# A four-layer network on one core: products split in place, three or four result banks, norms in place, later transposes

## What was changed

- hT has a full-size high part, h_hi; its low part, h_lo, lies in the place of hT itself. ACT and POOL split two token tiles of all features of the block at a time (in "seven" blocks the last feature tile of the first four token tiles apart), and TensorE reads the parts straight from there. The rings st and se are gone, with the copies of xT into them in layers 3 and 4: the down products read xT_hi and xT_lo.
- Down results go to three banks in "seven" blocks, four in opening ones, and two as before in layers 3 and 4. In "seven" blocks the early part of a third token tile stands ahead of the late parts.
- ACT writes the normalized rows over xres (except in layer 4 and after the state-space block, which keep xn); the copy back is gone. The transposes stand two pairs behind in TensorE's order, and the last two pairs fall into the next layer's first groups.
- The seven-scheme's gate rows are kept in hT itself, and no longer in gate_even and gate_odd.
- POOL's operations of the state-space part (atri, xsD, y_lo, the addition to xres) are cut into pieces of 256 elements per partition, the split of mix into 512s.
- Loops of PE and ACT around the down products are unrolled.

Cut to its core:

```diff
+        self.out_banks = (4, 5, 3) if self.seven else (4, 5, 6, 7) if self.opening else (4, 5)
+
+    def splits(self):
+
+        n = self.tiles
+        if not self.seven:
+            return [(q, 0, n) for q in range(NT // 2)]
+        return [(q, 0, n - 1) for q in (0, 1)] + [(q, n - 1, n) for q in (0, 1)] + [(q, 0, n) for q in (2, 3)]
+
+    def split_of(self, tile, early=False):
+
+        q = tile // 2
+        return self.split0 + q + (3 if self.seven and not early else 1)
+
+    def out_bank(self, tile):
+
+        return self.out_banks[tile % len(self.out_banks)]
...
-    hT, e = place("hT", [MAXT, T], at=region)
+    hT, _ = place("hT", [MAXT, T], at=region)
+    h_lo, e = place("h_lo", [MAXT, T], F32R, at=region)
+    h_hi, e = place("h_hi", [MAXT, T], F32R, at=e)
...
-                pool.tensor_tensor(atri[:, :, :], tri[:, :].unsqueeze(1).to_broadcast([P, 2 * NH, P]),
-                                   a.unsqueeze(2).to_broadcast([P, 2 * NH, P]), ALU.mult
-                                   ).then_inc(S["atri_done"], 1)
+                for i in range(NH):
+                    ins = pool.tensor_tensor(atri[:, 2 * i:2 * i + 2, :], tri[:, :].unsqueeze(1).to_broadcast([P, 2, P]),
+                                             a[:, 2 * i:2 * i + 2].unsqueeze(2).to_broadcast([P, 2, P]), ALU.mult)
+                ins.then_inc(S["atri_done"], 1)
...
-                pool.tensor_tensor(y_lo[:, :, :], y[:, :, :], y_hi[:, :, :].bitcast(F32), ALU.subtract
-                                   ).then_inc(S["ylo_done"], 1)
+                for i in range(0, NH, 2):
+                    ins = pool.tensor_tensor(y_lo[:, i:i + 2, :], y[:, i:i + 2, :], y_hi[:, i:i + 2, :].bitcast(F32),
+                                             ALU.subtract)
+                ins.then_inc(S["ylo_done"], 1)
...
+            def split_lo(b, i):
+
+                q, first, stop = b.splits()[i]
+                at = slice(2 * q * P, 2 * (q + 1) * P)
+                pool.wait_ge(S["split_hi"], b.split0 + i + 1)
+                pool.tensor_tensor(h_lo[:, first:stop, at], hT[:, first:stop, at],
+                                   h_hi[:, first:stop, at].bitcast(F32), ALU.subtract).then_inc(S["split_lo"], 1)
...
-                hi, lo = (se_hi, se_lo) if b.moe else (st_hi, st_lo)
-                ins = act.activation(hi[u][:, 0:KD, :], xT_hi[:, :, tok(tile)].bitcast(F32), ACT.Copy)
-                if b.moe:
-                    act.activation(lo[u][:, 0:KD, :], xT_lo[:, :, tok(tile)].bitcast(F32), ACT.Copy)
...
+            def split_hi(b, i):
+
+                q, first, stop = b.splits()[i]
+                at = slice(2 * q * P, 2 * (q + 1) * P)
+                if b.seven:
+                    made = b.units[-1].index + (i >= 2)
+                    wait(act, "odd_done", made)
+                    wait(act, "even_done", made)
                 else:
-                    ins.then_inc(S["st_hi_done"], 1)
-
-            def stage_h(b, tile, u, part=None):
-
-                wait(act, "down_mm", b.down0 + tile - (2 if b.seven else 1))
-                first, stop, name = 0, b.tiles, "st_hi_done"
-                if part is not None:
-                    made = b.units[-1].index + (part == "late")
-                    wait(act, "odd_done" if tile % 2 else "even_done", made)
-                if part == "early":
-                    stop, name = b.tiles - 1, "early_hi"
-                elif part == "late":
-                    first = b.tiles - 1
-                k = KD if b.moe else 0
-                dst = se_hi if b.layer == "E" else st_hi
-                act.activation(dst[u][:, k + first:k + stop, :], hT[:, first:stop, tok(tile)], ACT.Copy
-                               ).then_inc(S[name], 1)
-
-            def stage_hi(b, tile, u):
-                if b.attention or b.moe:
-                    stage_x(b, tile, u)
-                if not b.attention:
-                    stage_h(b, tile, u)
+                    wait(act, "h_done", b.group1 - (2 if q < 2 else 0))
+                copy(h_hi[:, first:stop, at], hT[:, first:stop, at], "split_hi")
...
-                act.activation(xn[u][:, :], src, ACT.Identity, scale=ry[:, u:u + 1], bias=shift[:, u:u + 1]
+                dst = xn[u][:, :] if b.moe else src
+                act.activation(dst, src, ACT.Identity, scale=ry[:, u:u + 1], bias=shift[:, u:u + 1]
                                ).then_inc(S["out_done" if b.moe else "xn_done"], 1)
-
-            def keep_xn(tile, u):
-
-                copy(xres[:, bass.ds(tile, 1), :], xn[u][:, :].unsqueeze(1), "xres_done")
...
-                copy(gate_even[u.bank][:, :], bank[b0][:, :], "top_done")
+                copy(of_h(u, 0), of_bank(b0), "top_done")
...
-                    dve.wait_ge(S["xres_done"], b.pending.kept0 + tile + 1)
+                    dve.wait_ge(S["xn_done"], b.pending.norm0 + tile + 1)
...
-                    turn(a.norm0 + 2 * q + u, u, 6 + u)
+                    tile = 2 * q + u
+                    j = a.norm0 + tile
+                    pe.wait_ge(S["xn_done"], j + 1)
+                    wait(pe, "xT_lo_done", j - 1)
+                    src = xn[u][:, :] if a.layer == "SSD" else xres[:, tile, :]
+                    for k in range(KD):
+                        ins = pe.transpose(bank[6 + u][:, k * P:(k + 1) * P], src[:, k * P:(k + 1) * P], ident[:, :])
+                    ins.then_inc(S["tr_mm"], 1)
...
-                group(b, g, 0, 0, 0)
+                turns = [lambda q=q: turn_pair(pending, q) for q in (NT // 2 - 2, NT // 2 - 1)]
+                early = pending is not None and not late
+                group(b, g, 0, 0, 0, turns[0] if early else None)
+                if pending is not None and late and not ssd:
+                    turns[0]()
                 if ssd:
                     finish_ssd()
                     wait(pe, "cs_done", NT - 1)
                     wait(pe, "y1_done", NT)
                 pe.wait_ge(S["w_lo1"], use(b.layer, b.first + 2 * p + 1) + 1)
-                turns = lambda: turn_pair(pending, NT // 2 - 1)
-                group(b, g + 1, 1, 1, 0, turns if pending is not None and not late else None)
+                group(b, g + 1, 1, 1, 0, turns[1] if early else None)
...
-            def down(b, tile, u, part=None):
-
+            def down(b, tile, part=None):
+
+                at = tok(tile)
                 first, n = 0, KD if b.attention else b.tiles
                 if part == "early":
                     n = b.tiles - 1
-                    pe.wait_ge(S["early_lo"], b.early0 + tile + 1)
                     wait(pe, "even_done", b.units[-1].index)
+                elif part == "late":
+                    first = b.tiles - 1
+                if b.attention:
+                    wait(pe, "xT_lo_done", b.norm0 - NT + tile + 1)
                 else:
-                    pe.wait_ge(S["st_hi_done"], b.down0 + tile + 1)
-                    pe.wait_ge(S["st_lo_done"], b.down0 + tile + 1)
-                    if part == "late":
-                        first = b.tiles - 1
-                k0 = KD if b.moe else 0
-                s_hi, s_lo = (se_hi, se_lo) if b.layer == "E" else (st_hi, st_lo)
-                slot = tile % 3 if b.seven else u
+                    pe.wait_ge(S["split_lo"], b.split_of(tile, part == "early"))
                 if b.moe:
 
                     wait(pe, "routed_done", tile - 1)
                     for k in range(KD):
-                        ins = mm3(bank[6 + u][:, :], s_hi[u][:, k, :], s_lo[u][:, k, :],
+                        ins = mm3(bank[6 + tile % 2][:, :], xT_hi[:, k, at], xT_lo[:, k, at],
                                   mix_hi[:, k, :], mix_lo[:, k, :], k == 0, k == KD - 1)
                     ins.then_inc(S["route_mm"], 1)
                 if part != "late":
-                    wait(pe, "r_done", b.down0 + tile - 1)
+                    wait(pe, "r_done", b.down0 + tile - len(b.out_banks) + 1)
+                s_hi, s_lo = (xT_hi, xT_lo) if b.attention else (h_hi, h_lo)
                 w_hi, w_lo = (mix_hi, mix_lo) if b.attention else (wd_hi, wd_lo)
                 for k in range(first, n):
-                    ins = mm3(bank[4 + u][:, :], s_hi[slot][:, k0 + k, :], s_lo[slot][:, k0 + k, :],
+                    ins = mm3(bank[b.out_bank(tile)][:, :], s_hi[:, k, at], s_lo[:, k, at],
                               w_hi[:, k, :], w_lo[:, k, :], k == 0, part != "early" and k == n - 1)
...
-                keep = b.final and not b.moe
-
-                def down_pair(p, previous):
-
-                    for u in range(2):
-                        down(b, 2 * p + u, u)
-                    if previous is not None:
-                        turn_pair(*previous)
-
+                begin = 0
                 if b.seven:
-                    down(b, 0, 0, "early")
+                    down(b, 0, "early")
                     fourth(b, former)
-                    down(b, 1, 1, "early")
-                    for u in range(2):
```

(128 more changed lines are left out.)

142 lines of the change are left out of this document (32 added, 110 removed).

## The computation

```python
# layer 1: state-space (Mamba-2) block, then gated MLP, 1792 wide
h = res + mamba2(rmsnorm(x, ln1_w), ...)
mlp = silu(h2 @ gate_w.T) * (h2 @ up_w.T) @ down_w.T      # h2 = rmsnorm(h, ln2_w)
# layer 2: gated MLP, 1376 wide (padded to 1408)
y = (silu(x @ W_gate.T) * (x @ W_up.T)) @ W_down.T
# layer 3: attention over a batch of one: the causal softmax is over one key,
# so it is x @ (wv folded into the projection), one 512x512 matrix, "mix"
# layer 4: shared relu^2 MLP, 1024 wide, plus a latent expert
shared_out = relu(x @ up_w) ** 2 @ down_w
routed_out = (x @ fc1_w @ expert_w) * sum(top2(x @ gate_w)) @ fc2_w
out = layernorm(shared_out + routed_out, ln_gamma, ln_beta)
```

## Baseline

| | before |
|---|---|
| time, median of 3 | 778.76 us (777.36 to 779.29) |
| the profiled execution's own time | 777.47 us |
| its span | 775.7 us |
| PE busy | 719.1 us (93%) |
| DVE busy | 435.9 us (56%) |
| ACT busy | 331.7 us (43%) |
| POOL busy | 340.3 us (44%) |
| mean granted TensorE clock | 0.98 |
| share of PE in the chain that ended last | 73% |
| share of DVE in it | 15% |

### Profiler output for the unedited kernel

One profiled execution on the slowest core, in us unless ns is written; L12 is line 12 of the kernel. 1 busy time (PEld: TensorE's weight loads), 2 busy tenths in 40 slices (PEclk: granted clock), 3 DMA queues, 4 the chain that ended last, 5 costly groups with the idle time before them and its releaser, 6 DMA issues.

```text
span 775.7 us, 9396 instructions
## 1 busy us (share of the span) xinstructions
PE 719.1 (93%) x3130; PEld 559.4 (72%) x3130; DVE 435.9 (56%) x831; ACT 331.7 (43%) x594; POOL 340.3 (44%) x274
## 2 busy tenths in 40 slices
PE   3899999998999999999999999999997999999991
PEld 1577745776787787878877887877875786787771
DVE  5656443798578243434458296333449783543477
ACT  2325416663233452443537332542545665324333
POOL 2200033664086765656652195677636111422341
PEclk9899999999999999999999999999999999999996
DMA  7698102000010120110210100120010002101002
GB/s 273 254 248 190 55 0 81 1 2 1 28 54 28 54 91 5 69 54 28 84 53 29 54 29 27 62 88 28 28 55 28 0 1 55 55 1 27 1 27 82
DMA packets 15690, 45.14 MB, mean 58 GB/s; under 512 B 2081, under 2 KB 2081, under 8 KB 14625
## 3 DMA queue, kind: packets, MB, share of 16 engines
q1 hardware_dynamic: 14784, 38.32, 14.5%
q0 software_dynamic: 864, 6.29, 3.9%
HBM read 42.51 MB, written 2.10 MB: 58 GB/s over the span
## 4 chain that ended last, share of the span: by engine, by line
PE 73%; DVE 15%; issue 5%; ACT 3%; POOL 1%; DMA 1%; SPq 0%; DVEq 0%; ACTq 0%; POOLq 0%
PE bank L1610 22%; PE bank L1612 21%; PE bank L1611 21%; PE bank L1707 4%; PE bank L1619 1%; DVE stat L1142 1%; DMA lat_fc<-in_fc 1%; DVE xT_lo L1180 1%; PE bank L1647 1%; DVE rest L1404 1%; DVE y L1326 1%; POOL rb L600 1%; PE bank L1655 1%; ACT xn L918 1%; DVE rest L1424 1%
## 5 line engine op out<-in xcount | busy, mean ns | idle before, releaser
L466 POOL TENSOR_TENSOR up_lo<-raw,up_hi 128x1024 fp32r<-128x1024 f32 (+1 forms) x35 | 76.2, 2179 | 189.3 <-ACT up_hi L680 189.3
L1610 PE MATMUL bank<-xT_hi,up_hi 128*128 128x512 f32 x374 | 149.2, 399 | 5.7 <-DVE xT_lo L1180 5.5
L1612 PE MATMUL bank<-xT_hi,up_lo 128*128 128x512 f32 x374 | 147.3, 394 | 0.0
L1611 PE MATMUL bank<-xT_lo,up_hi 128*128 128x512 f32 x374 | 147.3, 394 | 0.0
L593 POOL TENSOR_TENSOR st_lo<-hT,st_hi 128x512 fp32r<-128x512 f32 (+3 forms) x71 | 75.0, 1073 | 59.9 <-ACT st_hi L895 59.9
L1610 PEld LDWEIGHTS bank<-xT_hi,up_hi 128*128 128x128 f32 x374 | 71.3, 191 | 23.5 <-DVE xT_lo L1180 4.9
L1610 PE MATMUL bank<-wd_hi,st_hi 128*128 128x512 f32 x200 | 81.1, 405 | 6.1 <-POOL st_lo L593 2.9
L1612 PEld LDWEIGHTS bank<-xT_hi,up_lo 128*128 128x128 f32 x374 | 71.2, 190 | 15.2
L1611 PEld LDWEIGHTS bank<-xT_lo,up_hi 128*128 128x128 f32 x374 | 71.4, 191 | 14.8 <-issue 0.2
L1612 PE MATMUL bank<-wd_hi,st_lo 128*128 128x512 f32 x200 | 79.3, 397 | 0.0
L1611 PE MATMUL bank<-wd_lo,st_hi 128*128 128x512 f32 x200 | 79.1, 395 | 0.0
(11 more groups left out here) (230 smaller groups left out, 1536.0 us busy)
## 6 DMA issues: line engine op xcount, KB each, us to landing
raw<-in_up_M SPq DMA_DIRECT2D x14, 512.0 KB, 3.3
wps<-in_wp POOLq DMA_DIRECT2D x6, 1024.0 KB, 11.4
raw<-in_up_F SPq DMA_DIRECT2D x11, 512.0 KB, 3.3
raw<-in_down_M SPq DMA_DIRECT2D x6, 512.0 KB, 3.3
raw<-in_w_in SPq DMA_DIRECT2D x5, 512.0 KB, 7.3
raw<-in_down_F SPq DMA_DIRECT2D x5, 512.0 KB, 3.5
xres<-in_x SPq DMA_DIRECT2D x4, 512.0 KB, 7.6
wps<-in_wp SPq DMA_DIRECT2D x1, 2048.0 KB, 9.9
```

Of the source, the lines that this page charges most:

```text
L466: pool.tensor_tensor(dst, src, hi.bitcast(F32), ALU.subtract).then_inc(S[f"w_lo{slot}"], 1)
L1610: pe.matmul(out, s_hi, m_hi, start=first, stop=False, skip_group_check=onto)
L1611: pe.matmul(out, s_hi, m_lo, start=False, stop=False, skip_group_check=onto)
L1612: return pe.matmul(out, s_lo, m_hi, start=False, stop=last, skip_group_check=onto)
```

## Timing with the edit

Faster: a run takes 2.4% less time than it did.

The changed kernel takes 756.76 us (median of 4 runs, 756.41 to 757.69) and the kernel before, on the same chip, 778.06 us; the ratio is 0.9756, with a 95% interval of 0.9732 to 0.9779. The span of the profiled execution fell from 775.7 to 755.2 us.

A forecast was written before the change was run, and what follows sets the result against it. TensorE was taken to bound the kernel, busy for 719.1 of 775.7 us. Gains of 16.5 us less 3 us for new waits gave 778.8 - 13.5 = 765.3 us; likeliest 765 us, range 756 to 774.

The forecast's parts named there:

- the waits for xT_lo: TensorE's 5.5 us of waits before xT_lo, mostly at the start and in the state-space part: 1 us counted as gain.
- The splits ahead: Waits for st_lo, 2.9 us: splits of two token tiles made ahead for a block, and the third early tile, give 2.5 us.
- the banks: TensorE's 2.4 us of waits for DVE to empty a bank: a third and fourth bank give 2 us.
- The later transposes: 8.0 us wait before transposes until ACT wrote xn: two pairs later, copies back gone, down products cover it, 7 us back.
- new waits: Later bigger splits, and the last two pairs' norms in the next layer's first groups: 3 us taken off the gain.
- its way to the other side: Norm wait only moves to next layer's first groups, POOL's splits delay DVE's norm steps: 783 us; chance of slower 0.04.
- The smaller pieces on POOL: State-space stage, TensorE idle 5.5 us: cuts into 256s let small DVE steps in between POOL's operations, 1.5 us.
- The clock: Norms of layer 2, clock at 0.96 from 560 to 600 us: fewer gaps give 1.5 us.
- ACT's staging copies in layer 4: Layer 4: the staging copies of xT vanish from ACT, for another 1 us.

## Afterwards

### Why the prediction was right in its direction and 8.5 us short

The forecast was 765.3 us, from a sum of 13.5 us; measured were 756.8 us, 21.3 us less than the kernel before. That lies inside the stated range of 756 to 774 us by 0.8 us only. The direction was right, and so were most of the mechanisms in the sum, but nearly every term had the wrong size, and one, the waits for xT_lo, brought nothing.

**The main cause of the result** is that TensorE no longer waits in the five down stages inside the layers (the products of a block's hidden features with its rows of the down matrix), 8.9 us of the 20.5 us of span: they fell from 105.8 to 96.9 us together. It took two parts of the change. With result banks cut back to two in the changed kernel (and the third early tile gone with them) the five stages took 114.9 us, and the kernel 779.8 us in place of 757.1 us. With the products split one tile at a time again, banks kept, they took 100.3 us and the kernel 761.4 us. The additional banks are the larger part: they let TensorE go on while DVE, held up by POOL's large splits, empties none for some 8 us. How much of it the third early tile brings was not run alone. It stands in the three "seven" blocks only, and of the 18.0 us between 114.9 and 96.9 us, 13.5 fell in the two opening blocks, which don't have it.

**The splits ahead (2.5 us) and the banks (2 us)** were the terms that were mis-sized most: together 4.5 us, and 8.9 us measured. The terms were read from the idle time before TensorE's matmuls, 5.3 us in eleven waits, all of them in these five stages. In the spacing of the matmuls one such wait costs 0.2 to 0.3 us more than its idle time shows: a wait of 0.8 us idle put the next matmul 0.95 us late and the one behind it another 0.1 us. In the profile's rows matmuls of 512 columns last 0.39 us each and start every 0.227 us, so 0.16 us of a wait lies under the matmul before it. The Trainium skill states the overlap that this rests on in "TensorE: Matmul & The Clock Gate", Step-by-step: what each phase is for: the drain of one matmul overlaps the fill of the next; the 0.39 and 0.227 us agree. The two terms were also summed as if independent. They are not: with two banks the splits ahead cost 9 us against the kernel before, in an execution that was 3.8 us longer than the median of its kernel.

**The later transposes (7 us)** gave 5.6 us by themselves: with the transposes one pair behind again the kernel took 762.7 us in place of 757.1 us, 2.8 us more at each of the ends of layers 1 and 2. Against the kernel before only 4.5 us were left, all at layer 2's, because the rest of the change made the norms later. At the end of layer 1 the stage took 73.5 us before, 76.3 us with the transposes one pair behind, and 73.5 us in the changed kernel: the later place just gives back what the rest costs, 2.8 us, near the 3 us that the forecast took off for new waits. The reason of that loss was for the most part another than the forecast's: DVE's first addition of the last block now starts 8.4 us after the block's first down product, where it started after 6.3 us, because nine more matmuls, the early part of the third token tile, stand ahead of it (9 x 0.227 = 2.0 us). In the run with two banks, which lacks that tile, it was 6.7 us at layer 1. The first additions at the end of layer 2, in the kernel before (stage from 574.30 us) and in the changed one (from 561.38 us):

```profile
580.64 0.69 DVE L1516 TENSOR_TENSOR xres<-xres,bank 128x512 f32<-128x512 f32 x1 [2.06 <-PE bank L1612]
```

```profile
569.74 0.69 DVE L1449 TENSOR_TENSOR xres<-xres,bank 128x512 f32<-128x512 f32 x1 [4.07 <-PE bank L1549]
```

No run leaves the tile out at the layer ends alone. The rest of the loss is what the forecast had named as its way to the other side, POOL's operations holding up the norm's small steps. At the end of layer 1 one step stands for 2.0 us beside a split of 2.4 us. At the end of layer 2 POOL's splits and its split of mix stand in a row and hold four steps for 1.2 us each. With the split of mix held back those steps took 0.16 us, the wait before that pair's transposes was gone, and the time turned up in the next pairs: 756.6 us. The 783 us given for that way did not come, and six or seven steps of 2.3 us on 765.3 us would make 779 to 781 us. Its other half, a wait moved into the next layer's first groups, came as 0.8 us in layer 2.

**The waits for xT_lo (1 us)**, most of them at the start and in the state-space part, did not shrink: 5.5 us before, 6.2 us after, the new 0.8 us among them. This step of the forecast failed; it had no reason beside it.

**The smaller pieces on POOL (1.5 us)** gave 2.5 us: the state-space part fell from 69.4 to 66.9 us, and was 69.4 us again with whole operations, the kernel then 759.4 us. The step was right and undersized, since y*z, 1.05 us before and 0.80 us after, is held as well as the small steps it was read from.

**The clock (1.5 us)** gave more in the two profiled executions. At full level a matmul starts every 0.227 us, at the lower 0.427 us. After the first 30 us three stretches of 3.4 us ran at the lower level before (from 205.7, 591.4 and 601.7 us), and one after (from 580.1 us); each costs about 1.5 us, so 3 us came back, 1.5 us of them inside the 4.5 us of layer 2's end. (In the first 30 us the lower level lasted 6.8 us before and 3.4 us after, but the start up to the state-space part's second chunk took 126.0 and 125.8 us.) The stretch at 205.7 us lay behind an idle time of 1.7 us that the changed kernel still has, there without a fall of the clock; no run tied that to an edit. Part of it changes from execution to execution: on the two chips of the later runs most executions of the kernel before had a mean clock of 0.985 to 0.987 and took 774 to 776 us, where the profiled one had 0.98 and took 777.5 us.

**ACT's staging copies in layer 4 (1 us)** gave 1.0 us up to TensorE's last matmul, and another 2.1 us came behind it, which the forecast left out. The 1.0 us are a gain of 2.25 us over the layer's last products, less 1.27 us by which its first down and up stages became longer; the wait for a split ahead of the last products grew there from 0.7 to 1.5 us. Before, TensorE waited 1.6 us in two places until ACT had scaled the routed part of a result, and it no longer does. DVE finished the last pair but one at 758.7 us, 0.2 us before TensorE's last matmul began (758.9 us); in the changed kernel at 736.5 us, 4.0 us ahead of the last matmul (740.5 us). The copies stood between ACT's scalings of two tiles (747.35 and 749.50 us), but POOL's staging split also held one norm step of DVE for 1.3 us in each of two pairs, 0.15 us now. This was read from the two traces; no run separates the copies from the split.

### What to carry to other kernels

A result bank more was not worth its own wait here but the longest time in which the engine that empties it was held up; change the two together, and look at what the emptying engine does behind the first result. VectorE's small norm steps and its sums of two SBUF operands took turns with GpSimd's operations, so the longest GpSimd operation sets how long each such step may last: cut it where a chain of small steps runs beside it, or keep it out of that time altogether; moving it along the chain brought nothing. Work put ahead of the first result of a layer's last block delays the layer's first norm by its own length. Price a wait of TensorE from the starts of its matmuls, not from the idle time before them.

### What the runs showed of the hardware

A two-element step of DVE took 0.16 us alone and, beside POOL, what POOL's running operation took: 1.2 us beside 512 elements. Sums of two SBUF operands of 1,024 elements took 2.2 to 2.3 us beside small splits and 3.3 to 3.4 us beside large ones. An operation with one operand in PSUM and one in SBUF isn't held: the addition of a bank to xres took 0.67 to 0.69 us throughout. Nor is the norm's statistics step, which reads one operand: 0.67 to 0.70 us throughout. For DVE operations with two inputs in SBUF, or in a mode that uses both ports, the Trainium skill, "SBUF — State Buffer", SBUF: two separate sides, calls the port pair that DVE shares with POOL an exclusive lock, taken for a whole instruction by whichever starts first; the traces agree. Pieces cost POOL something: 1,024 elements took 2.00 us whole and 0.65 us in each of four pieces, and its busy time in 80 us of the state-space part rose from 39.8 to 47.8 us, while the part became 2.5 us shorter.

The same idle time of TensorE, 1.7 us at the start of an up stage, was followed by the lower clock level in the kernel before and in the run with two banks, and by full clock in the changed kernel and in the runs with tile-by-tile splits, with whole POOL operations, with the transposes one pair behind and with the split of mix held back. The length of the idle time alone did not decide it here.
